# The place of the weighted sums in TensorE's step: a graph network with sorted edges

## The chip, the cores and the metric

The kernel runs on one core of a Trainium2 chip. The core has five engines that each run their own program in order and meet at semaphores: TensorE (PE, matrix products; its loads of the stationary operand are shown apart as PEld), VectorE (DVE), ScalarE (ACT), GpSimd (POOL) and SyncE (SP), which issues transfers. Times are microseconds on the device; the metric is the median time of the runs, lower is better.

## The reference

There are 12,500 nodes with 128 features and 200,000 edges sorted by their target `dst`; `src` is arbitrary. Two layers follow each other. The first sums the rows of the sources into each target and applies two dense layers. The second is attention over the edges of each target:

```python
def _L1_gnn_ref(x, edge_index, edge_type, edge_vector, gamma, beta, Wt, bt, Wq, bq, Wk, bk, Wv, bv):
    ...
    x_j = h[src]
    x_i = h[dst]
    t = gelu(concatenate([x_j, edge_vector], axis=1) @ Wt + bt)
    q = x_i @ Wq + bq
    k = t @ Wk + bk
    attn = sum(k * q, axis=-1, keepdims=True) * edge_type / d_sqrt
    m = segment_max(attn, dst)
    e = exp(attn - m[dst])
    s = segment_sum(e, dst)
    a = e / (s[dst] + EPS_SM)
    msg = a * (t @ Wv + bv)
    aggr = segment_sum(msg, dst)
    return residual + gelu(aggr)
```

## The kernel before

The edges are cut into 98 chunks of 2048; a chunk is 16 columns of 128 edges, four quads of four columns. The first sweep (`gin_sweeps`) makes the first layer and, for each node, the row that the second layer gathers (`source_rows`: the node's part of `@ Wt`). The second sweep (`attention_sweeps`), from some 2070 us of the span on, is where the change lies. It runs once over the chunks; a maximum that rises later fades the sums made before it.

The work of a chunk is spread over several steps. In step f, each engine works for the chunks f, f-1 (`mid`), f-2 (`late`), f-3 (`last`) and f-4 (`e`), in the order that its `step` function is written in; `over_stages` calls it for each step, and the middle of the sweep is a hardware loop of four steps.

- POOL gathers the 16 columns of source rows of a chunk into one of four buffers `t` (`gather_chunk`, line 514), one indirect DMA each. Before a chunk it waits until its list of indices is in, and until the sums of the chunk four back are done (`t_used`), since they read the buffer.
- PE, for each quad of chunk f: `turn_rows` (1132, 1136) transposes the gathered rows into the bank `pre_ps` and adds the edges' part. It waits for the quad's gathers and for ACT's Gelu of the quad before, which reads that bank (`tT_sb`). `turn_gelu` (1145) turns the Gelu's result back, `scores` (1159) multiplies it with the keys of a window of nodes.
- Between the quads PE serves the older chunks: `totals` of `last` (1202) behind quad 0; `turn_scores` of `mid` (1167), which turns DVE's window maxima, behind quad 1's rows; `spread_maxima` (1175) and `end_products` (1212, 1213) behind quad 2; and at the end of the step `spread_running` (1181), which spreads the running maxima of `mid` over the partitions, and `sums` of `late` (1188, 1189, 1193): 16 products of the rows `t` with the exponentials `e_hot`, in 32 matmuls, into `sum_ps`, after two matmuls that clear the banks.
- DVE, in this order: `add_sums` of `last`; the mask of f (`misses`, 440); `block_maxima` (1371) and `raise_maxima` (1390) of `mid`; `below_maxima` (1405), which waits for 1181; `end_sum`; `score` of f (up to the window maxima, 1351); `pair_sums` of `mid`.
- ACT, in this order: the four Gelus (1256) and copies (1260) of f; `exps` of `mid` (1270), which waits for 1405; `take` of `last` (1280, 1281). Exp and Gelu each load their table first, so there are two table loads a step.
- SP loads the edges' features, keys, weights and fades, each when the work that used the buffer is done.

Rows with L456, L466 or `ISA` are register loads and small instructions of the sequencer. The functions that the diff touches, and what calls them:

Of the kernel before, what the change touches and what calls it, by code (L numbers as in the profile page):

```python
# [75 lines left out]
def wait(eng, sem, value):  # L76

    if isinstance(value, int) and value <= 0:
        return
    eng.wait_ge(sem, value)  # L80
# [373 lines left out]
def load_offsets(eng, regs, g, c):  # L454

    eng.load(regs, g["offset"][0:1, bass.ds(c * BPC, BPC)])  # L456
# [7 lines left out]
def inside(eng, reg):  # L464

    return eng.snap(reg, min_val=0, max_val=SPAN - WIN)  # L466
# [501 lines left out]
def attention_sweeps(nc, a, g, arow, qk, ck, fades, first, res, span):  # L968
# [4 lines left out]
    with ExitStack() as ctx:  # L973
# [74 lines left out]
        with nc.Fori(0, span + 1, WIN):  # L1048
            with nc.Block() as block:
# [72 lines left out]
                def _(pe):  # L1122
                    spread_starts(pe, g, w, capped, bank)

                    def turn_rows(f, q):
                        c, h, j = f.c, f.h, f.j
                        if not f.last or q < QUADS - 1:
                            wait(pe, gathered[f.k][q], 64 * (f.g + 1))
                        if q > 0:
                            wait(pe, s["tT_sb"], QUADS * c + q)  # L1130
                        for k in range(4):
                            pe.matmul(pre_ps[:, k * P:(k + 1) * P], t[f.k][:, 4 * q + k, :], g["ident"][:, :], is_transpose=True,  # L1132
                                      start=(k == 0), stop=False, skip_group_check=True)
                        if q % 2 == 0:
                            wait(pe, ev_in[q // 2], 16 * (c + 1))
                        pe.matmul(pre_ps[:, :], w_edge[:, :], evT[q // 2][:, 512 * (q % 2):512 * (q % 2 + 1)],  # L1136
                                  start=False, stop=True, skip_group_check=True).then_inc(s["pre_ps"], 1)

                    def turn_gelu(f, q):
                        c = f.c  # L1140
                        if q == QUADS - 1:
                            wait(pe, s["tT_sb"], QUADS * (c + 1))
                        wait(pe, s["t_sb"], QUADS * c + q)
                        for k in range(4):
                            mm = pe.transpose(t_ps[:, k * P:(k + 1) * P], tT[q % 2][:, k * P:(k + 1) * P], g["ident"][:, :])  # L1145
                        mm.then_inc(s["t_ps"], 1)

                    def scores(f, q):

                        c, h, j = f.c, f.h, f.j
                        if q == 0:
                            wait(pe, qw_in[j], 32 * (h + 1))
                            wait(pe, s["prod"], c)
                        for n in range(4 * q, 4 * q + 4):
                            if n % SUB == 0:
                                off = inside(pe, pe_regs[f.k][n // SUB])
                            o = 512 * (n // half) + (n % half) * WIN
                            mm = pe.matmul(sc_ps[:, o:o + WIDE], tT[q % 2][:, (n % 4) * P:(n % 4 + 1) * P],  # L1159
                                           qw[j][:, bass.ds(off, WIDE)], start=True, stop=True)  # L1160
                        mm.then_inc(s["sc_q"], 1)

                    def turn_scores(bk):
                        c = bk.c
                        wait(pe, s["xm"], c + 1)
                        for k in range(BPC // 2):
                            mm = pe.transpose(xm_bank[0:2 * WIN, k * P:(k + 1) * P], xm[:, k * 2 * WIN:(k + 1) * 2 * WIN],
                                              g["ident"][:, :])
                        mm.then_inc(s["xm_ps"], 1)

                    def spread_maxima(bk):
                        c = bk.c
                        wait(pe, s["bm"], c + 1)
                        for k in range(BPC // 2):
                            mm = pe.transpose(row_bank[0:1, k * 2 * WIN:(k + 1) * 2 * WIN], bm[:, k:k + 1],  # L1175
                                              g["ident"][0:2 * WIN, 0:2 * WIN])
                        mm.then_inc(s["bm_ps"], 1)
# [5 lines left out]
                    def sums(bk):  # L1183
                        c, h, j = bk.c, bk.h, bk.j
                        wait(pe, s["e_hot"], c + 1)
                        wait(pe, s["sadded"], c)
                        wait(pe, s["miss"], c + 3 if bk.base is not None else min(c + 3, NCH))
                        pe.matmul(sum_ps[:, 0:QSPAN], zeros[0:1, 0:P], zeros[:, :], start=True, stop=True, skip_group_check=True)
                        pe.matmul(tot_ps[0:33, 0:SPAN], zeros[0:1, 0:33], zeros[:, 0:SPAN], start=True, stop=True, skip_group_check=True)
                        offs = [inside(pe, reg) for reg in pe_regs[bk.k]]  # L1190
                        for b, off in enumerate(offs):
                            for k in range(b * SUB, (b + 1) * SUB):
                                mm = pe.matmul(sum_ps[:, bass.ds(off, WIDE)], t[bk.k][:, k, :], e_hot[j][:, k, :],  # L1193
                                               start=False, stop=True, skip_group_check=True)
                            if (b + 1) % (BPC // PARTS) == 0:
                                mm.then_inc(s["t_used"], 1)

                    def totals(bk):
                        wait(pe, s["pairs"], bk.c + 1)
                        for b, reg in enumerate(pe_regs[bk.k]):  # L1200
                            off = inside(pe, reg)
                            mm = pe.matmul(tot_ps[0:33, bass.ds(off, WIN)], g["ones"][:, 0:33], pairs[:, b, :],
                                           start=False, stop=True, skip_group_check=True)
                        mm.then_inc(s["sums_ps"], 1)

                    def end_products(e):
                        c = e.c
                        wait(pe, s["took"], 2 * (c + 1))
                        if e.at is not None and e.at >= NCH - 3:
                            pe.wait_ge(s["end_sum"], c)  # L1210
                        for k in range(MT):
                            pe.matmul(end_ps[:, k, :], tc[:, k * P:(k + 1) * P], wv[:, :], start=True, stop=False)  # L1212
                            mm = pe.matmul(end_ps[:, k, :], own_total[:, k * P:(k + 1) * P], bv[32:33, :], start=False, stop=True)  # L1213
                        mm.then_inc(s["end_ps"], 1)

                    def step(f, mid, late, last, e):
                        if f:
                            if f.at != 0:
                                load_offsets(pe, pe_regs[f.k], g, f.c)
                            turn_rows(f, 0)  # L1220
                        if last:
                            totals(last)
                        if f:
                            turn_rows(f, 1)
                            if f.at == 0:
                                pe.wait_ge(w["tables"], 7)
                                load_offsets(pe, pe_regs[f.k], g, f.c)
                            turn_gelu(f, 0)
                            scores(f, 0)
                        if mid:  # L1230
                            turn_scores(mid)
                        if f:
                            turn_rows(f, 2)
                            turn_gelu(f, 1)
                            scores(f, 1)
                        if mid:
                            spread_maxima(mid)
                        if e:
                            end_products(e)
                        if f:  # L1240
                            turn_rows(f, 3)
                            turn_gelu(f, 2)
                            scores(f, 2)
                            turn_gelu(f, 3)
                            scores(f, 3)
                        if mid:
                            spread_running(mid)
                        if late:
                            sums(late)
                    over_stages(pe, step, 5, 2 * PEEL)  # L1250

                @block.scalar
# [237 lines left out]
```

## Time and profile before

| what | value |
|---|---|
| median of 3 runs | 4100.69 us (4095.62 to 4102.67) |
| profiled execution, its own time | 4094.38 us |
| its span, first to last instruction | 4092.7 us |
| PE busy in 2100 to 4050 us | 1830.61 of 1950 us |
| POOL busy in 2100 to 4050 us | 1480.79 |
| DVE busy in 2100 to 4050 us | 1262.28 |
| ACT busy in 2100 to 4050 us | 926.28 |

A timeline row gives the start in the span, the duration of the instructions that it merges, the engine, the line in the kernel, and in brackets how long the engine stood idle before it and what ended that.
### The profile page before, as it was taken

What the parts mean: (1) busy time and instruction counts of PE and PEld (TensorE: products, weight loads), DVE (VectorE), ACT (ScalarE), POOL (GpSimd) and SP (SyncE); (2) the same over time, 40 slices, a digit from 0 to 9 for tenths busy, and PEclk for the clock granted to TensorE, in tenths of its full rate; (3) what the DMA queues carried; (4) which work ended last, traced back from release to release, by engine and by line L of the source; (5) the groups of instructions that cost most, each with busy time, mean ns of one, the idle gap of its engine ahead of it and who ended that gap; (6) DMA issues with size and microseconds to landing.
All of it is one profiled execution on the core that took longest, in us unless ns stands there. A gap on an engine that the chain in (4) does not pass through costs nothing. (4 is left out here: it accounts for less than half of the span.)

```text
span 4092.7 us, 75295 instructions
## 1 busy us (share of the span) xinstructions
PE 3299.3 (81%) x19146; PEld 2580.3 (63%) x19147; DVE 1932.8 (47%) x6898; ACT 1591.4 (39%) x3225; POOL 3032.3 (74%) x3332
## 2 busy tenths in 40 slices
PE   1488777767766777777669999999999999999998
PEld 1366555555555555555557777777777777777776
DVE  6333222222222222222246666666666666666665
ACT  5433222222222222222244444444444444444443
POOL 6667777777777777777667777777777777777773
PEclk5555555565556555555679999999999999999998
DMA  5222222222222222222244444444444444444442
GB/s 165 78 83 83 78 78 77 78 78 78 78 78 78 78 81 79 79 79 78 74 124 138 141 138 138 138 140 135 143 138 138 138 138 138 141 138 141 138 146 74
DMA packets 390065, 446.29 MB, mean 109 GB/s; under 512 B 111768, under 2 KB 314734, under 8 KB 390000
## 3 DMA queue, kind: packets, MB, share of 16 engines
q1 hardware_dynamic: 276940, 233.83, 19.0%
q0 software_dynamic: 100096, 205.20, 17.9%
q10 hardware_dynamic: 12964, 6.53, 0.5%
q8 instruction: 25, 0.41, 0.0%
q14 instruction: 40, 0.33, 0.0%
HBM read 387.05 MB, written 58.21 MB: 109 GB/s over the span
## 5 line engine op out<-in xcount | busy, mean ns | idle before, releaser
L514 POOL DMA_INDIRECT attention_t<-source_rows,attention_idx x1548 | 1478.6, 955 | 457.1 <-issue 453.4
L514 POOL DMA_INDIRECT gin_hs<-h_rows,gin_idx x1500 | 1434.9, 957 | 443.7 <-issue 443.4
L698 PE MATMUL gin_sums<-gin_hot,gin_hs 128*128 128x40 f32 x3136 | 683.1, 412 | 0.0
L698 PEld LDWEIGHTS gin_sums<-gin_hot,gin_hs 128*128 128x128 f32 x3136 | 668.7, 328 | 22.4 <-issue 21.7
L1256 ACT ACTIVATE attention_tT<-attention_pre_ps 128x512 f32<-128x512 f32 x392 | 234.0, 597 | 884.8 <-PE attention_pre_ps L1136 884.8
L1136 PE MATMUL attention_pre_ps<-attention_evT,attention_w_edge 128*128 128x512 f32 x784 | 417.4, 615 | 0.0
L1159 PE MATMUL attention_sc_q<-attention_qw,attention_tT 128*128 x3136 | 412.4, 275 | 0.0
L1159 PEld LDWEIGHTS attention_sc_q<-attention_qw,attention_tT 128*128 128x128 f32 x3136 | 390.9, 196 | 0.0
L1193 PE MATMUL attention_sum_ps<-attention_e_hot,attention_t 128*128 128x96 f32 x3136 | 379.4, 280 | 0.0
L692 PE MATMUL gin_sums<-gin_zeros 1*128 1x264 bf16 x98 | 36.2, 370 | 425.0 <-DMA gin_hs<-h_rows,gin_idx 299.0
L1193 PEld LDWEIGHTS attention_sum_ps<-attention_e_hot,attention_t 128*128 128x128 f32 x3136 | 363.3, 194 | 12.4 <-issue 0.5
L926 DVE TENSOR_TENSOR acc<-acc,gin_sums 128x264 f32 x98 | 42.1, 430 | 683.9 <-PE gin_sums L698 681.5
L1132 PE MATMUL attention_pre_ps<-ident,attention_t 128*128 128x128 f32 x1568 | 255.5, 286 | 124.4 <-DMA attention_t<-source_rows,attention_idx 117.1
L692 PEld LDWEIGHTS gin_sums<-gin_zeros 1*128 1x128 bf16 x98 | 9.6, 98 | 495.0 <-issue 495.0
L804 ACT ACTIVATE gin_n_zT<-gin_c_bank,eps 128x256 f32<-128x256 f32 x98 | 46.3, 473 | 694.6 <-PE gin_c_bank L716 694.1
L1145 PEld LDWEIGHTS attention_t_ps<-ident,attention_tT 128*128 128x128 f32 x1568 | 196.0, 145 | 175.2 <-issue 165.6
L1390 DVE TENSOR_TENSOR attention_lines<-attention_lines,attention_row_bank 1x40 f32 x784 | 144.3, 184 | 332.6 <-issue 133.9
L1132 PEld LDWEIGHTS attention_pre_ps<-ident,attention_t 128*128 128x128 f32 x1568 | 174.8, 145 | 167.7 <-issue 124.6
L1405 DVE TENSOR_TENSOR attention_masked<-attention_masked,attention_row_bank 128x80 f32<-128x80 f32 x784 | 126.2, 230 | 273.4 <-PE attention_row_bank L1181 273.1
L1145 PE MATMUL attention_t_ps<-ident,attention_tT 128*128 128x128 f32 x1568 | 247.1, 282 | 0.0
L1260 ACT ACTIVATE attention_t<-attention_t_ps 128x512 f32<-128x512 f32 x392 | 232.7, 594 | 25.3 <-PE attention_t_ps L1145 24.8
L492 ACT ACTIVATE gin_m_std<-gin_m_mv,ln_eps 128x2 f32<-128x2 f32 x294 | 85.2, 290 | 339.0 <-DVE gin_m_mv L486 338.5
(186 smaller groups left out, 5101.6 us busy)
## 6 DMA issues: line engine op xcount, KB each, us to landing
attention_evT<-in_edge_attr_cols SPq DMA_DIRECT2D x196, 512.0 KB
attention_t<-source_rows,attention_idx POOLq DMA_INDIRECT x1548
gin_hs<-h_rows,gin_idx POOLq DMA_INDIRECT x1500, 2.5
attention_qw<-qk_cols SPq DMA_DIRECT2D x98, 160.0 KB
attention_cw<-qk_bias_cols SPq DMA_DIRECT2D x98, 132.0 KB
attention_fade<-fades SPq DMA_DIRECT2D x98, 132.0 KB
gin_x<-in_x SPq DMA_DIRECT2D x98, 128.0 KB
residual_rows<-gin_r SPq DMA_DIRECT2D x98, 128.0 KB, 2.0
```

What stands on the lines that cost most here:

```text
L492: act.activation(m["std"][:, :], m["mv"][:, :, 1], ACT.Sqrt, bias=g["ln_eps"][:, 0:1]).then_inc(s["std"], 1)
L514: gp.indirect_dma_start(out=out[:, k, :], out_offset=None, in_=rows[:, :], compute_op=op, in_offset=bass.IndirectOffsetOnAxis(ap=idx[:, k: ...
L698: mm = pe.matmul(sums[j][:, bass.ds(off, WIN)], hs[bk.k][:, k, :], hot[j][:, k, :], start=False, stop=True, skip_group_check=True)
L1132: pe.matmul(pre_ps[:, k * P:(k + 1) * P], t[f.k][:, 4 * q + k, :], g["ident"][:, :], is_transpose=True, start=(k == 0), stop=False, skip_g ...
L1136: pe.matmul(pre_ps[:, :], w_edge[:, :], evT[q // 2][:, 512 * (q % 2):512 * (q % 2 + 1)], start=False, stop=True, skip_group_check=True).th ...
L1145: mm = pe.transpose(t_ps[:, k * P:(k + 1) * P], tT[q % 2][:, k * P:(k + 1) * P], g["ident"][:, :])
L1159: mm = pe.matmul(sc_ps[:, o:o + WIDE], tT[q % 2][:, (n % 4) * P:(n % 4 + 1) * P], qw[j][:, bass.ds(off, WIDE)], start=True, stop=True)
L1193: mm = pe.matmul(sum_ps[:, bass.ds(off, WIDE)], t[bk.k][:, k, :], e_hot[j][:, k, :], start=False, stop=True, skip_group_check=True)
L1256: act.activation(tT[q % 2][:, :], pre_ps[:, :], ACT.Gelu).then_inc(s["tT_sb"], 1)
L1260: act.activation(t[f.k][:, 4 * q:4 * q + 4, :].rearrange("p k d -> p (k d)"), t_ps[:, :], ACT.Copy).then_inc(s["t_sb"], 1)
L1390: v.tensor_tensor(some, some, row_bank[0:1, b * WIN:(b + 1) * WIN], ALU.max).then_inc(s["raised"], 1)
L1405: v.tensor_tensor(masked[j][:, cols, :], masked[j][:, cols, :], row_bank[:, bass.ds(off, WIN)].unsqueeze(1).to_broadcast([P, SUB, WIN]), A ...
```

## The change

In PE's step, the call of `sums` for the chunk two steps back moves from the end of the step to the middle: behind `end_products`, ahead of quad 3. What it does and what it waits for stay as they are. No other engine's program differs.

```diff
--- before.py
+++ after.py
@@ -1237,6 +1237,8 @@
                             spread_maxima(mid)
                         if e:
                             end_products(e)
+                        if late:
+                            sums(late)
                         if f:
                             turn_rows(f, 3)
                             turn_gelu(f, 2)
@@ -1245,8 +1247,6 @@
                             scores(f, 3)
                         if mid:
                             spread_running(mid)
-                        if late:
-                            sums(late)
                     over_stages(pe, step, 5, 2 * PEEL)
 
                 @block.scalar
```

The two places are on PE, in the second sweep; the names in brackets are the semaphores that an instruction waits for, some under the name of an earlier owner of the same semaphore. First the middle of a step, from the second half of `end_products` on, before:

```order
L1212 MATMUL attention_xm_bank<-attention_wv,attention_tc 128x129
L1213 MATMUL attention_xm_bank<-attention_bv,attention_lines 128x129
L1132 MATMUL attention_pre_ps<-ident,attention_t 128x128 [waits attention_a_tT_sb,attention_gathered_1_3]
L1132 MATMUL attention_pre_ps<-ident,attention_t 128x128 x3
L1136 MATMUL attention_pre_ps<-attention_evT,attention_w_edge 128x512
L1145 MATMUL attention_t_ps<-ident,attention_tT 128x128 [waits head_tables_ready]
L1145 MATMUL attention_t_ps<-ident,attention_tT 128x128 x3
```

and now, at the same place:

```order
L1212 MATMUL attention_xm_bank<-attention_wv,attention_tc 128x129
L1213 MATMUL attention_xm_bank<-attention_bv,attention_lines 128x129
L1188 MATMUL attention_sum_ps<-attention_zeros 128x320 [waits head_latest_ready,head_zero_ready,head_ones_ready]
L1189 MATMUL attention_tot_ps<-attention_zeros 33x264
L466 ISA
L1193 REGISTER_ALU
L1193 MATMUL attention_sum_ps<-attention_e_hot,attention_t 128x96 x2
```

Quad 3's transposes (1132), with their waits for the gathers and for the Gelu, now stand behind the sums (1193) and behind the three semaphores that 1188 waits for. Second the end of a step, from the last scores on, before:

```order
L466 ISA
L1159 MATMUL attention_sc_q<-attention_qw,attention_tT 128x96 x2
L1181 MATMUL attention_row_bank<-attention_lines,ones 128x264 [waits head_steps_ready]
L1188 MATMUL attention_sum_ps<-attention_zeros 128x320 [waits head_latest_ready,head_zero_ready,head_ones_ready]
L1189 MATMUL attention_tot_ps<-attention_zeros 33x264
L466 ISA
L1193 REGISTER_ALU
L1193 MATMUL attention_sum_ps<-attention_e_hot,attention_t 128x96 x2
L1193 ISA
```

and now, with the next chunk's quad 0 behind it:

```order
L1159 MATMUL attention_sc_q<-attention_qw,attention_tT 128x96 x2
L466 ISA
L1159 MATMUL attention_sc_q<-attention_qw,attention_tT 128x96 x2
L1181 MATMUL attention_row_bank<-attention_lines,ones 128x264 [waits head_steps_ready]
L456 TENSOR_LOAD places
L1132 MATMUL attention_pre_ps<-ident,attention_t 128x128 [waits attention_gathered_2_0]
L1132 MATMUL attention_pre_ps<-ident,attention_t 128x128 x3
L1136 MATMUL attention_pre_ps<-attention_evT,attention_w_edge 128x512 [waits attention_ev_in_0]
```

Line 1181 is now the last matmul of the step: the next chunk's quad 0 follows it at once, where before the sums stood between the two.

## Rows read from the trace of the kernel before

**Rows 1.** Waits of 2500 to 3500 us: engine, line waited for.

```profile
engine line waited for: us in total, times, longest us
...
POOL attention_t L514 <- issue: 231.9, 786, 0.3
...
DVE attention_masked L1405 <- PE attention_row_bank L1181: 140.2, 49, 3.4
...
PE attention_pre_ps L1132 <- DMA attention_t<-source_rows,attention_idx: 56.9, 38, 3.0
```

**Rows 2.** Groups of instructions on POOL, 2500 to 3500 us.

```profile
line engine op names shapes xcount | busy us, mean ns | idle before us <-releasers
...
L514 POOL DMA_INDIRECT attention_t<-source_rows,attention_idx x792 | 757.5, 956 | 233.8 <-issue 231.9 <-DMA attention_idx<-in_src_chunks 1.8
...
L508 POOL TENSOR_TENSOR spare<-ones 1x1 f32<-1x1 f32 x50 | 9.4, 188 | 0.8
```

**Rows 3.** Timeline of PE: line 1181 in the first and the 97th step.

```profile
start us, us, engine line op out<-in xcount [idle before <-releaser]
...
2104.85 0.71 PE L1181 MATMUL attention_row_bank<-attention_lines,ones 1*128 1x264 f32 x2
...
4045.76 0.71 PE L1181 MATMUL attention_row_bank<-attention_lines,ones 1*128 1x264 f32 x2
```

**Rows 4.** Timeline of PE in one step (full clock), around 3001 to 3023 us.

```profile
3001.43 0.60 PE L1132 MATMUL attention_pre_ps<-ident,attention_t 128*128 128x128 f32 x4
...
3003.58 0.66 PE L1132 MATMUL attention_pre_ps<-ident,attention_t 128*128 128x128 f32 x4
...
3009.28 0.44 PE L1175 MATMUL attention_row_bank<-ident,attention_bm 80*1 80x80 f32 x4
...
3015.37 0.71 PE L1181 MATMUL attention_row_bank<-attention_lines,ones 1*128 1x264 f32 x2
...
3015.92 0.29 PE L1188 MATMUL attention_sum_ps<-attention_zeros 1*128 1x320 bf16 x1
...
3020.00 0.60 PE L1132 MATMUL attention_pre_ps<-ident,attention_t 128*128 128x128 f32 x4
...
3022.15 0.66 PE L1132 MATMUL attention_pre_ps<-ident,attention_t 128*128 128x128 f32 x4
```

**Rows 5.** Timeline of DVE in the same step.

```profile
3016.20 1.35 DVE L1405 TENSOR_TENSOR attention_masked<-attention_masked,attention_row_bank 128x80 f32<-128x80 f32 x8 [2.71 <-PE attention_row_bank L1181]
...
3025.85 0.82 DVE L440 TENSOR_TENSOR attention_miss<-attention_tot_ps,rel 128x640 f32<-128x640 f32 x1
...
3026.59 0.68 DVE L1371 TENSOR_REDUCE attention_bm<-attention_xm_bank 80x4 f32<-80x512 f32 x1
```

**Rows 6.** Timeline of ACT in the same step.

```profile
3017.58 0.74 ACT L1270 ACTIVATE attention_e_hot<-attention_masked 128x640 f32<-128x640 f32 x1 [0.65 <-DVE attention_masked L1405]
...
3018.91 0.42 ACT L1280 ACTIVATE attention_tc<-acc 128x256 f32 x1 [0.58 <-issue]
...
3019.35 0.42 ACT L1281 ACTIVATE attention_lines<-rows 1x256 f32 x1
...
3019.78 1.28 ACT L1256 ACT_TABLE_LOAD   x1
...
3021.50 0.60 ACT L1256 ACTIVATE attention_tT<-attention_pre_ps 128x512 f32<-128x512 f32 x1 [0.44 <-PE attention_pre_ps L1136]
```

**Rows 7.** Timeline of PE: first and last long wait, and two quads.

```profile
2137.55 0.66 PE L1132 MATMUL attention_pre_ps<-ident,attention_t 128*128 128x128 f32 x4 [2.60 <-DMA attention_t<-source_rows,attention_idx]
...
3552.53 0.65 PE L1132 MATMUL attention_pre_ps<-ident,attention_t 128*128 128x128 f32 x4 [1.27 <-DMA attention_t<-source_rows,attention_idx]
...
3554.32 1.03 PE L1159 MATMUL attention_sc_q<-attention_qw,attention_tT 128*128 x8
...
3593.78 1.05 PE L1132 MATMUL attention_pre_ps<-ident,attention_t 128*128 128x128 f32 x4 [2.54 <-DMA attention_t<-source_rows,attention_idx]
...
3597.18 1.08 PE L1159 MATMUL attention_sc_q<-attention_qw,attention_tT 128*128 x8
...
3977.24 0.65 PE L1132 MATMUL attention_pre_ps<-ident,attention_t 128*128 128x128 f32 x4 [2.32 <-DMA attention_t<-source_rows,attention_idx]
```

**Rows 8.** Windows: busy time of the engines, then granted clock, DMA share, GB/s.

```profile
core 0: us, PE busy (x) PEld busy (x) DVE busy (x) ACT busy (x) POOL busy (x), PEclk, DMA share, GB/s
...
3595.00:3600.00 5.00, 5.00 (x27) 3.41 (x25) 0.73 (x4) 1.19 (x2) 3.92 (x6) 0.77 0.17 48
...
2100.00:4050.00 1950.00, 1830.61 (x13437) 1454.74 (x13438) 1262.28 (x4049) 926.28 (x1536) 1480.79 (x1627) 0.98 0.46 138
```

**Rows 9.** Timeline of PE in the drain: one run of sums.

```profile
4061.75 6.93 PE L1193 MATMUL attention_sum_ps<-attention_e_hot,attention_t 128*128 128x96 f32 x32
```

## Prediction

> **What bounds the kernel now.** I read the second sweep alone, since the first one is not touched. The waits of its middle come first [rows 1]: over 1000 us GpSimd (POOL), which gathers the source rows, waits for nothing but its own issue, 231.9 us in 786 pieces of at most 0.3 us. TensorE (PE) waits for those gathers 38 times, 56.9 us in all; VectorE (DVE) waits 140.2 us for the running maxima that PE spreads at line 1181, in 49 waits, one a chunk. The reader sees one engine without slack and two with some. The groups give the rate [rows 2]: 792 gathers in 1000 us, 1.263 us each with the small L508 between chunks, so 16 of them make 20.20 us a chunk. The timeline gives the step as it is: line 1181 runs once a chunk, and between its first row and the row of the last gathered chunk's step there are 96 steps, (4045.76 - 2104.85) / 96 = 20.22 us each [rows 3]. So the sweep goes at the gathers' pace.
>
> How much faster PE could go is read in one step without a wait for a gather [rows 4]: quad 0 starts at 3001.43, and the next chunk's at 3020.00, 18.57 us. That leaves PE 20.22 - 18.57 = 1.65 us a step. Any lengthening of PE's own turn beyond 1.65 us makes PE the bound.
>
> **The change part by part.** Nothing is added or removed: on PE 32 matmuls of line 1193 and the two clearing matmuls (1188, 1189) move from behind line 1181 to ahead of quad 3. From 1188's start at 3015.92 to the next quad 0 at 3020.00 they hold PE 4.08 us [rows 4]. PE issues no DMA there, and SyncE, ScalarE (ACT), DVE and POOL run the same programs. What moves is when PE reaches what now stands behind: quad 3 and, above all, line 1181, which DVE waits for each step.
>
> Call T the end of line 1181 in the step shown, 3015.37 + 0.71 = 3016.08 [rows 4]. Two loops start at T, and each comes back to T one step later.
>
> The loop by ACT. DVE subtracts the spread maxima at 3016.20 (1.35 us) [rows 5]; ACT exponentiates from 3017.58 for 0.74, copies from 3018.91 and again until 3019.78, then loads the Gelu table, 1.28 us, to 3021.06 [rows 6]. Only then can it take the next chunk's quad 0. In the shown step it is free 0.44 us before its input comes (3021.50). From T that is 4.98 us, the Gelu of 0.60 ends at T + 5.58, and quad 1, which needs the PSUM bank that this Gelu reads, can start at T + 5.64 (it starts 0.05 behind the Gelu in the row: 3022.15 after 3022.10) [rows 4, 6]. From quad 1 to the end of line 1181 PE needs 3016.08 - 3003.58 = 12.50 us [rows 4]. Before, 5.64 + 12.50 = 18.14 us: below PE's own 18.57, because the 4.08 us of sums lay inside the first part, beside DVE's and ACT's work. After, the sums lie in the second part: 5.64 + 12.50 + 4.08 = 22.22 us.
>
> The loop by DVE. From T it subtracts, adds a bias to the scores, masks and reduces them, adds the sums of an older chunk, makes the next mask and reduces the block maxima without a wait, until 3026.59 + 0.68 = 3027.27, T + 11.19 [rows 5]. PE's line 1175 needs that. With 0.1 us to hand it over, and 3016.08 - 3009.28 = 6.80 us from 1175's start to T [rows 4], before: 18.09 us; after, with the sums behind 1175: 22.17 us. The two loops come out alike, and I take 22.2 us for the step: 3.6 over PE's own turn, 2.0 over the gathers' pace. The cover that is lost is exactly the 4.08 us.
>
> The moved waits. The sums wait for their exponentials (made at the end of the step before), for the older chunk's sums to be added, and for the mask (L440), because it reads a spare corner of the bank that is cleared. L440 ends at 3025.85 + 0.82 = 3026.67, T + 10.59 [rows 5]; PE reaches the sums behind 1175 and the end products, at T + 13 or so. So they should not wait; queued behind them would be quad 3. POOL's release of a row buffer comes earlier, and it does not wait for one now [rows 1], so nothing is gained there. SyncE's loads follow quad 3 and are used at the same distance from T as before, so I cost them at nothing.
>
> The clock. The lost 3.6 us are one wait. PE would do quad 0 and the totals after T (quad 0 to quad 1 is 2.15 us, 3020.00 to 3022.15 [rows 4], and it starts 0.16 ahead of T, as 1188 did), so it stands from T + 2.0 to T + 5.6. In the sweep before, PE has 35 waits of over 2 us for gathers, none longer than some 3.0 [rows 1]; the first and the last are shown [rows 7]. After 20 of them the matmuls run at half speed for a while. One such: after 2.54 us idle, from quad 2's first transpose to its scores takes 3597.18 - 3593.78 = 3.40 us, where it takes 3554.32 - 3552.53 = 1.79 at full clock [rows 7], and the granted clock of 3595 to 3600 is 0.77, part at 2.4 and part at 1.2 GHz, where the sweep has 0.98 [rows 8]. So one fall costs 1.61 us, and now on the path, since PE is the bound. With a wait longer than any before I expect it more often than 20 in 35 (0.92 us a step) and at most each step (1.61 us); I take three steps in four, 1.2 us.
>
> The Trainium skill (TensorE: Matmul & The Clock Gate, section on HAM oscillation) says that a loop in which every turn has a long wait between its matmuls falls back to the low clock each turn. By that rule the clock's term would be 1.61 us in each step, which is rival 1 below. This case's trace shows the fall behind 20 of 35 shorter waits.
>
> The sum against the profiled execution's own time, 4094.4 us (span 4092.7): 22.2 + 1.2 = 23.4 us a step, 3.2 over 20.22, times 96 steps is 307 us, so 4401. The drain behind the last gathered chunk, where one run of sums takes 6.93 us at the low clock [rows 9], keeps its work in nearly the same chain: between -7 and +7 us, taken as nothing. The median of the runs stands 6 us above the profiled execution, so I forecast 4407. This case's own range goes from 0.92 us (22.2 + 0.92 = 23.1 us, 4380) to nearly 1.61 us of clock (4446): 4375 to 4440.
>
> **The rivals.** (1) The clock falls in each step. For it: the waits are longer than any before, and they come once a turn, each at the same place. 22.2 + 1.61 = 23.8 us, 3.6 over 20.22, times 96: 4094.4 + 346 + 6 = 4446. Against it: waits of nearly 3 us left the clock up. (2) The loops lengthen and the clock stays up. For it: 15 of the 35 waits left no mark, and a steady beat could fall well each time. Then 96 x 2.0 = 190 us: 4291. (3) No change. If ACT's copies or DVE's work could slip out of the loop, PE's turn would stay under 20.2 us and the gathers would hide it: 4101. Against it: these engines run in program order and their programs are the same; 2.0 of the 3.6 us would have to vanish. (4) Faster. The earlier sums free a row buffer a quarter of a step earlier; were POOL held by that, its chunks would start earlier. Its price is what the step has beyond POOL's rate: 20.22 - 20.20 = 0.02 us x 96, with at most 7 us in the drain: 4092 at best; it decides only if PE's turn stays below 20.2. Against it: POOL shows no wait for a buffer [rows 1]. (5) Worse. PE waits a second time in the step, at line 1175, whose loop is only 0.05 us shorter than ACT's, and the clock falls behind both: 22.2 + 3.2 = 25.4 us, + 500 us, 4600; in half of the steps 4520.
>
> **How the numbers follow.** The forecast 0.45, a fall in each step 0.22, clock up 0.13, worse 0.09, no change 0.07, faster 0.04 (half of it within 0.2%). With 0.2% (8 us) as what a measurement of this kernel can tell from none, faster than 4092 has 0.02, within it 0.09, slower 0.89. The range reaches down to the case of the steady clock, 4280, and up past a fall in each step, 4475; it leaves out no change at one end and two falls a step at the other.
>
> **What would show it.** Right: PE's waits for the Gelu (L1256) at line 1132, once a chunk and some 3.5 us, in place of those for gathers; line 1181 every 23 to 24 us; POOL idle some 3 us a chunk until its row buffer is free; DVE no longer waiting for 1181 but PE for DVE; the granted clock of the sweep below 0.98, around 0.9. Clock wrong: the same waits with every matmul at full speed and 22.2 us a step. Wrong altogether: line 1181 still every 20.2 us and POOL without a wait; then a part of ACT's or DVE's loop that I read as fixed is not.

## The result, and the profile after

The changed kernel takes 4405.68 us (4396.49 to 4408.30, 8 runs), the kernel before 4101.12 us (4095.52 to 4104.47, 8 runs): a ratio of 1.0741 (95% interval 1.0729 to 1.0752). The span of the profiled execution went from 4092.7 to 4404.0 us, 311.3 more.

The chain that ended last, by engine, first of before, then of after:

```profile
POOL 32%; issue 12%; PE 4%; DMA 1%; DVE 0%; SPq 0%; POOLq 0%; DVEq 0%; ACT 0%; ACTq 0%
```

```profile
PE 39%; ACT 5%; issue 3%; ACTq 2%; DVE 2%; DVEq 1%
```

The sweep that hung on POOL's gathers hangs on PE and ACT now. Where the engines wait, in the middle of the second sweep (engine, line, what for, then us in total, times, longest), after:

```profile
engine line waited for: us in total, times, longest us
...
DVE attention_masked L1405 <- PE attention_row_bank L1181: 280.0, 43, 6.5
...
POOL attention_t L514 <- issue: 219.9, 685, 0.9
...
PE attention_pre_ps L1132 <- ACT attention_tT L1256: 151.4, 43, 3.6
...
POOL spare L508 <- DMA attention_idx<-in_src_chunks: 118.2, 43, 3.8
```

Against [rows 1]: PE waits no more for gathers; once a chunk it waits for the Gelu, 151.4 / 43 = 3.5 us. POOL, which waited for nothing, stands 118.2 / 43 = 2.7 us a chunk, for its list of indices. DVE waits 280.0 / 43 = 6.5 us for line 1181, where it was 2.9.

Line 1181 in its first step and in the step of the last gathered chunk, 96 steps on, against [rows 3]:

```profile
2111.44 0.71 PE L1181 MATMUL attention_row_bank<-attention_lines,ones 1*128 1x264 f32 x2
...
4355.69 0.71 PE L1181 MATMUL attention_row_bank<-attention_lines,ones 1*128 1x264 f32 x2
```

(4355.69 - 2111.44) / 96 = 23.38 us a step, 3.16 more than 20.22: 303 of the 311 us. The sweep begins 6.6 us later (2111.44 against 2104.85; in the ten kernels below this row lies anywhere from 2102 to 2115, so no cause can be read from it) and the drain behind the last row is 1.4 us longer (4404.0 - 4355.69 = 48.3, before 46.9). One step, of all engines, against [rows 4 to 6]:

```profile
2999.63 0.71 PE L1181 MATMUL attention_row_bank<-attention_lines,ones 1*128 1x264 f32 x2
...
3000.46 1.27 DVE L1405 TENSOR_TENSOR attention_masked<-attention_masked,attention_row_bank 128x80 f32<-128x80 f32 x8 [6.51 <-PE attention_row_bank L1181]
...
3003.96 1.28 ACT L1256 ACT_TABLE_LOAD   x1
...
3005.13 0.18 POOL L508 TENSOR_TENSOR spare<-ones 1x1 f32<-1x1 f32 x1 [2.80 <-DMA attention_idx<-in_src_chunks]
...
3005.26 0.60 ACT L1256 ACTIVATE attention_tT<-attention_pre_ps 128x512 f32<-128x512 f32 x1
...
3005.91 0.66 PE L1132 MATMUL attention_pre_ps<-ident,attention_t 128*128 128x128 f32 x4 [3.43 <-ACT attention_tT L1256]
...
3008.25 1.86 PE L1159 MATMUL attention_sc_q<-attention_qw,attention_tT 128*128 x8
...
3012.39 1.03 PE L1159 MATMUL attention_sc_q<-attention_qw,attention_tT 128*128 x8
...
3013.25 0.44 PE L1175 MATMUL attention_row_bank<-ident,attention_bm 80*1 80x80 f32 x4
...
3019.00 0.60 PE L1132 MATMUL attention_pre_ps<-ident,attention_t 128*128 128x128 f32 x4
...
3023.15 0.71 PE L1181 MATMUL attention_row_bank<-attention_lines,ones 1*128 1x264 f32 x2
```

T is 2999.63 + 0.71 = 3000.34. DVE, ACT and its table load follow T at the distances of before, within 0.1 us; the Gelu that starts at 3005.26 ends at T + 5.52, and quad 1 starts at T + 5.57, 3.43 us after PE was ready. The first scores behind the wait (3008.25) take 1.86 us, where the next block of the same kind (3012.39) takes 1.03: the clock has fallen. The windows show it (busy time of PE, PEld, DVE, ACT, POOL, then granted clock, DMA share, GB/s):

```profile
3005.00:3010.00 5.00, 4.09 (x19) 3.43 (x20) 4.78 (x9) 2.04 (x4) 3.48 (x5) 0.71 0.29 69
...
2100.00:4350.00 2250.00, 1905.34 (x13430) 1518.11 (x13429) 1273.32 (x4031) 928.89 (x1530) 1486.52 (x1633) 0.94 0.40 120
```

0.71 in the five us behind the wait, part at 2.4 and part at 1.2 GHz, and 0.94 over the sweep, where [rows 8] have 0.98. From the sixth step on, 78 of 91 steps have such a fall and take 23.66 us in the mean; 13 have none and take 21.93, though PE waits at least 3.43 us for the Gelu in each of the 91. A fall costs 1.73 us.

### The profile page after: what moved, and what is told of

It reads as the page before. It is cut to its first block, busy times and chain, and to the rows that moved or that the text cites. A ratio compares the mean times of both kernels' runs of the same rounds, so it can differ in the third digit from the quotient of the medians.

```text
span 4404.0 us, 75295 instructions
## 1 busy us (share of the span) xinstructions
PE 3379.9 (77%) x19146; PEld 2646.0 (60%) x19147; DVE 1946.3 (44%) x6898; ACT 1597.8 (36%) x3225; POOL 3038.2 (69%) x3332
## 4 chain that ended last, share of the span: by engine, by line
PE 39%; ACT 5%; issue 3%; ACTq 2%; DVE 2%; DVEq 1%
PE attention_sum_ps L1193 8%; PE attention_sc_q L1159 8%; PE attention_pre_ps L1136 7%; PE attention_t_ps L1145 5%; PE attention_pre_ps L1132 4%; ACT L1256 3%; PE attention_xm_bank L1213 2%; PE attention_xm_bank L1212 2%; PE attention_row_bank L1181 1%; DVE attention_masked L1405 1%; ACT attention_tT L1256 1%; ACTq L432 1%; PE attention_xm_bank L1167 1%; ACTq L1274 1%; ACT attention_lines L1281 1%
## 5 line engine op out<-in xcount | busy, mean ns | idle before, releaser
L698 PEld LDWEIGHTS gin_sums<-gin_hot,gin_hs 128*128 128x128 f32 x3136 | 668.7, 328 | 22.3 <-issue 21.7
L1136 PE MATMUL attention_pre_ps<-attention_evT,attention_w_edge 128*128 128x512 f32 x784 | 456.7, 668 | 0.0
L1159 PE MATMUL attention_sc_q<-attention_qw,attention_tT 128*128 x3136 | 442.4, 289 | 0.0
L1159 PEld LDWEIGHTS attention_sc_q<-attention_qw,attention_tT 128*128 128x128 f32 x3136 | 425.5, 211 | 0.0
L1145 PEld LDWEIGHTS attention_t_ps<-ident,attention_tT 128*128 128x128 f32 x1568 | 217.4, 158 | 203.2 <-issue 193.6
L1145 PE MATMUL attention_t_ps<-ident,attention_tT 128*128 128x128 f32 x1568 | 273.9, 304 | 0.0
L508 POOL TENSOR_TENSOR spare<-ones 1x1 f32<-1x1 f32 x195 | 35.9, 184 | 326.0 <-DMA attention_idx<-in_src_chunks 251.3
```

The costliest lines, as they stand in the source:

```text
L698: mm = pe.matmul(sums[j][:, bass.ds(off, WIN)], hs[bk.k][:, k, :], hot[j][:, k, :], start=False, stop=True, skip_group_check=True)
```

## The experiments

All ten further kernels, with the mean step from line 1181's rows as above, and the usual length of a step without a fall of the clock, read from the same rows. Ratios are to the kernel before, on the same chip in the same series, whose medians were 4091 to 4111 us.

| kernel | us | ratio (interval) | mean step | step without a fall |
|---|---|---|---|---|
| sums at the end, ahead of 1181 | 4451.36 | 1.0857 (1.0836 to 1.0877) | 23.86 | 22.3 (one step) |
| half of the sums moved | 4110.73 | 1.0025 (1.0013 to 1.0036) | 20.36 | 20.2 |
| three quarters moved | 4234.47 | 1.0348 (1.0331 to 1.0365) | 21.69 | 21.1 |
| changed, matmuls in the wait | 4272.99 | 1.0421 (1.0400 to 1.0441) | 21.99 | 22.0 |
| changed, 1181 ahead of quad 3 | 4441.45 | 1.0831 (1.0813 to 1.0849) | 23.77 | 22.1 |
| changed, no table loads | 4356.43 | 1.0642 (1.0624 to 1.0660) | 22.93 | 21.8 |
| both of the last two | 4128.37 | 1.0096 (1.0079 to 1.0113) | 20.47 | 19.9 |
| the same, matmuls in the wait | 4130.09 | 1.0064 (1.0046 to 1.0081) | 20.38 | 19.9 |
| before, 12 gathers a chunk | 3933.58 | 0.9600 (0.9584 to 0.9616) | 18.58 | 18.57 |
| changed, 12 gathers a chunk | 4396.13 | 1.0725 (1.0707 to 1.0743) | 23.34 | 21.95 |

### The middle of the step, or the order against line 1181?

```diff
 # the kernel before, end of PE's step
+                        if late:
+                            sums(late)
                         if mid:
                             spread_running(mid)
-                        if late:
-                            sums(late)
```

> The kernel before, with one swap: the weighted sums stay at the end of TensorE's step but stand ahead of line 1181 in place of behind it; quad 3 is where it was. Theory A (what was lost is the cover of 4.08 us behind line 1181): both loops are as in the changed kernel, 22 us a step and the clock falling in most, so 4380 to 4430 us, and TensorE waits some 3.5 us a chunk for ScalarE's Gelu at line 1132. Theory B (what costs is that quad 3, its loads and the list of the next gathers come later): quad 3 is not delayed, so 4101 us.

It took 4451 us. PE's wait in its middle, as for the changed kernel:

```profile
PE attention_pre_ps L1132 <- ACT attention_tT L1256: 147.9, 42, 3.6
```

That is 3.5 us a chunk for the Gelu, though quad 3 stands where it stood. So the cost lies in what stands ahead of line 1181, and theory B falls. The time is 21 us above theory A's range: from the sixth step on, each of its steps has a fall of the clock (23.9 us), where the changed kernel is spared one in seven, and its own turn is some 0.4 us longer. The last rests on one late step of 22.33 us, whose fall lies ahead of the end of the Gelu, where PE has time to spare: the granted clock is 0.50 from 4355 to 4358.3 us and 1.00 from there to 4374.

### Half of the sums, and three quarters

```diff
                         if late:
-                            sums(late)
+                            sums(late, 0, 4)
...
                         if mid:
                             spread_running(mid)
+                        if late:
+                            sums(late, 4, BPC)
```

> The changed kernel with half of the sums moved back: the two clearing matmuls and four of the eight blocks ahead of quad 3 (0.44 + 3.64/2 = 2.26 us), the other four behind line 1181. Theory A (a step is the longer of the gathers' 20.22 us and of 18.14 us plus what stands ahead of line 1181): 18.14 + 2.26 = 20.4 us or a little less, at the gathers' pace, so 4095 to 4125 us, and no gain or loss to speak of. Theory C (each moved matmul costs its share): half of the 304 us, 4253 us.

4110.73 us, 0.25% above before: theory A's number, and theory C's 4253 falls. PE's wait for the Gelu:

```profile
PE attention_pre_ps L1132 <- ACT attention_tT L1259: 86.2, 50, 1.8
```

1.7 us a chunk, as long as the 1.65 us that PE has to spare. Most steps take 20.1 to 20.3 us, so the loop has just reached the gathers' pace, and the nine steps in which the clock falls (eight near 21.9 us, one of 25.1) are enough for the 9 us. Then with `6` in place of both `4`s:

> The changed kernel with a quarter of the sums moved back: the clearing matmuls and six of eight blocks ahead of quad 3 (0.44 + 2.73 = 3.17 us), two behind line 1181. From the half (20.17 us with 2.26 moved) and the whole (21.96 with 4.08, clock up), theory A reads a loop of 17.9 us plus what is moved: 21.1 us in steps without a fall of the clock, and a wait for the Gelu of 2.6 us a chunk, long enough for falls in some steps: 4183 us with none, 4270 with 20 of 35, 4340 with one in each. If it were proportional from the half on, without a floor at the gathers' pace: no different from this by the steps, so the steps decide: 21.1 us.

```profile
PE attention_pre_ps L1132 <- ACT attention_tT L1259: 122.7, 47, 2.7
```

4234.47 us, the wait 2.6 us, steps without a fall 20.98 to 21.17. With 0 us moved ahead the gathers' pace hides all; with 2.26, 3.17 and 4.08 us the step is 20.2, 21.1 and 21.9: what is moved, plus 17.9 us. Falls come in 37% of the steps ((21.69 - 21.06) / 1.7; counted, in 33 of 91), between theory A's two cases.

### The clock by itself

```diff
                         if last:
                             totals(last)
+                        if f and last:
+                            wait(pe, s["t_sb"], QUADS * f.c)
+                            for _ in range(12):
+                                pe.matmul(t_ps[:, 0:WIDE], g["ident"][:, :], g["ident"][:, 0:WIDE], start=True, stop=True)
```

> The changed kernel with twelve matmuls more in each step, behind the totals, where TensorE waits for the Gelu; nothing reads what they write, and at full clock they take some 2.8 of the 3.6 us. Theory A with the clock as a term of its own: the clock stays up, the step is the 21.9 us that the steps without a fall have, 1.45 us less than the mean of 23.38, so 4405 - 96 x 1.45 = 4266 us (4255 to 4290). If the clock is no part of it, or the added work lengthens the step: 4405 us or more.

4272.99 us, and the granted clock of 2110 to 4000 us, the last figure but two, is 1.00:

```profile
2110.00:4000.00 1890.00, 1825.72 (x14042) 1507.70 (x14043) 1126.15 (x3601) 822.35 (x1367) 1336.70 (x1469) 1.00 0.44 128
```

PE's wait for the Gelu is down to 30.3 / 45 = 0.7 us:

```profile
PE attention_pre_ps L1132 <- ACT attention_tT L1260: 30.3, 45, 0.8
```

More work in each step, and 133 us less time: with PE busy in the wait the clock does not fall once in these steps. Of the 91 steps from the sixth on, 89 take 21.87 to 22.09 us. So of the 304 us that the change costs, some 170 are the longer loop (21.99 - 20.22 = 1.77 us, 96 times) and some 133 the falls.

### Two loops, cut one at a time

Line 1181 behind the sums, ahead of quad 3, frees DVE's loop:

```diff
                         if late:
                             sums(late)
+                        if mid:
+                            spread_running(mid)
                         if f:
                             turn_rows(f, 3)
...
-                        if mid:
-                            spread_running(mid)
```

> The changed kernel with line 1181 also ahead of quad 3, right behind the sums; quad 3 is the end of the step. This takes 4.4 us out of VectorE's loop, which comes to some 19 us, and leaves ScalarE's, since ScalarE still has its last copy, two table loads, the exponentials and two copies between the end of quad 3 and the next Gelu: some 21.9 us. Theory A (either loop alone is enough): 4370 to 4410 us, with the wait for the Gelu as in the changed kernel. Theory D (it is line 1181 and VectorE behind it that decide): gathers' pace, 4101 us.

```profile
PE attention_pre_ps L1132 <- ACT attention_tT L1256: 151.2, 42, 4.1
...
DVE attention_masked L1405 <- PE attention_row_bank L1181: 103.1, 42, 2.5
```

DVE's wait falls from 6.5 to 2.5 us a chunk, PE's wait for the Gelu stays (3.6 us): ScalarE's loop alone holds the step at 22.1 us, and theory D falls. The 31 us above theory A's range are falls again: steps of some 23.6 to 24.2 us nearly every time (87 of 91 have a fall), where I had counted on some without.

This kernel leaves the exponentials out (a Gelu stands in their place), so that there is no table to load between the Gelus, which shortens ACT's loop:

```diff
-                        act.activation(fade_row[:, :], mdiff[:, :], ACT.Exp).then_inc(s["fade"], 1)
+                        act.activation(fade_row[:, :], mdiff[:, :], ACT.Gelu).then_inc(s["fade"], 1)
...
-                        act.activation(e_hot[j][:, :, 0:WIN], masked[j][:, :, :], ACT.Exp).then_inc(s["e_hot"], 1)
+                        act.activation(e_hot[j][:, :, 0:WIN], masked[j][:, :, :], ACT.Gelu).then_inc(s["e_hot"], 1)
```

> The changed kernel with Gelu in place of both Exps on ScalarE, which leaves the exponentials out of the computation and with them both table loads of a step. ScalarE's loop loses the 1.28 us of the Gelu's load (the other load lies ahead of line 1181's end): 20.7 us. VectorE's loop is as it was, 22.0. Theory A (two loops of like length): the step stays at 21.9 us without falls, TensorE waits less for the Gelu (2.3 us) and now 1.2 us at line 1175 for VectorE; 4260 us, up to 4350 with falls of the clock. Theory E (ScalarE's loop alone decides): 20.7 us, 4145 us and a little more for falls.

```profile
PE attention_pre_ps L1132 <- ACT attention_tT L1256: 98.3, 44, 2.3
...
PE attention_row_bank L1175 <- DVE attention_bm L1371: 16.6, 25, 0.7
```

The wait for the Gelu is 2.2 us in place of 3.5, and a new one stands at line 1175, for DVE's block maxima: 0.7 us in every second step. Steps without a fall take 21.6 to 21.9 us: DVE's loop holds them there, theory E falls. The time is 6 us above the range; the falls are as many as in the changed kernel (in 78 of 91 steps), but some of them now come behind line 1175.

Both together:

> The same without table loads (exponentials left out), and line 1181 ahead of quad 3, behind the sums: both loops are cut, ScalarE's to some 19.5 us and VectorE's to some 19. Theory A: below the gathers' 20.22 us, so the gathers set the pace again, 4095 to 4115 us, though the sums stand ahead of quad 3. If the place ahead of quad 3 costs by itself: 4200 us or more.

```profile
PE attention_pre_ps L1132 <- ACT attention_tT L1256: 46.8, 49, 1.2
...
PE attention_row_bank L1175 <- DVE attention_bm L1371: 8.7, 36, 0.3
```

The steps without a fall come down to 19.8 to 19.95 us, below the gathers' pace, with the sums ahead of quad 3 all the same: the place costs nothing by itself. But the kernel stays 1% above before (1.0096, where theory A's range reaches 1.003). Of its steps 27 in 91 have a fall, and the 96 steps take 24 us more than before ((20.47 - 20.22) x 96). Timeline of PE in one of them:

```profile
3014.28 0.66 PE L1132 MATMUL attention_pre_ps<-ident,attention_t 128*128 128x128 f32 x4 [1.03 <-ACT attention_tT L1256]
...
3020.30 0.44 PE L1175 MATMUL attention_row_bank<-ident,attention_bm 80*1 80x80 f32 x4 [0.16 <-DVE attention_bm L1371]
...
3020.93 0.48 PE L1213 MATMUL attention_xm_bank<-attention_bv,attention_lines 1*128 1x129 f32 x2
...
3022.39 5.44 PE L1193 MATMUL attention_sum_ps<-attention_e_hot,attention_t 128*128 128x96 f32 x32
```

The last waits ahead of the slow sums (5.44 us in place of 3.81) are 1.03 us, eight us earlier, and 0.16 us at line 1175. To see whether the 1.0 us is the cause, four of the idle matmuls were put into it:

> The kernel with both loops cut (exponentials and table loads left out, line 1181 ahead of quad 3), which came out 1.0096 of the kernel before in place of 1.00, with four matmuls more in the 1.0 us that TensorE still waits for the Gelu; nothing reads them. Theory F (its rest is the falls of the clock, 26 in the sweep's middle, each some 1.6 us, and they go with the wait for the Gelu): no falls, the gathers' pace, 0.997 to 1.003 of the kernel before. Theory G (the falls there come from something else, such as the short wait at line 1175 and the products of one row behind it): the falls stay and so does 1.01.

```profile
PE attention_pre_ps L1132 <- DMA attention_t<-source_rows,attention_idx: 6.8, 11, 1.2
...
PE attention_row_bank L1175 <- DVE attention_bm L1375: 4.6, 21, 0.3
```

PE waits for nothing of note now, in the middle of the sweep, and still the clock falls 13 times from 2300 to 3105 us; behind that the gathers set the pace and it falls no more until 3979. The time is 1.0064 of before: neither theory's number. Of the 30 us by which its profiled span exceeds that of before (4122.7 against 4092.7), 15 lie in the steps; 10 lie ahead of the first row of line 1181 (2115.11) and 4 behind the last gathered chunk. The wait for the Gelu is not the cause of these falls. What stands ahead of them is the wait at line 1175; one of the 13, with the slow sums behind it:

```profile
2886.64 0.44 PE L1175 MATMUL attention_row_bank<-ident,attention_bm 80*1 80x80 f32 x4 [0.30 <-DVE attention_bm L1375]
...
2888.73 5.44 PE L1193 MATMUL attention_sum_ps<-attention_e_hot,attention_t 128*128 128x96 f32 x32
```

Each of the 13 has such a wait, of 0.14 to 0.30 us, two to three us ahead of it, and of these waits there are only seven between 3215 and 4030 us. No kernel took them away by themselves, so the cause stays open.

### What the gathers allow

Three gathers a quad in place of four, in the kernel before and in the changed one (the fourth column's rows are left out):

```diff
-                            wait(pe, gathered[f.k][q], 64 * (f.g + 1))
+                            wait(pe, gathered[f.k][q], 48 * (f.g + 1))
...
-                                             cols=range(4 * q, 4 * q + 4))
+                                             cols=range(4 * q, 4 * q + 3))
```

> The kernel before with three gathers in each quad in place of four (the fourth column's rows are left out), so that POOL needs some 15.2 us a chunk. Theory A (before, the gathers set the pace and TensorE has 1.65 us a step to spare): the step falls to TensorE's own turn, 18.6 us, so 4101 - 96 x 1.64 = 3944 us (3935 to 3975). If the gathers were not the bound: 4101 us.

Line 1181 (here 1183) in three steps that follow each other:

```profile
3009.44 0.71 PE L1183 MATMUL attention_row_bank<-attention_lines,ones 1*128 1x264 f32 x2
...
3028.01 0.71 PE L1183 MATMUL attention_row_bank<-attention_lines,ones 1*128 1x264 f32 x2
...
3046.58 0.71 PE L1183 MATMUL attention_row_bank<-attention_lines,ones 1*128 1x264 f32 x2
```

18.57 us from one to the next, 0.960 of the time: the turn that the prediction read from one step without a wait is what PE does when nothing holds it.

> The changed kernel with the same fewer gathers. Theory A (the loops through ScalarE and VectorE set the pace, not the gathers nor their later index list): the same 23.4 us a step as with all gathers, 4405 us (4385 to 4425). Theory B (the gathers start later, behind an index list that comes later, and that is the cost): at least a third of the 304 us goes, 4300 us or less.

```profile
L514 POOL DMA_INDIRECT attention_t<-source_rows,attention_idx x514 | 494.6, 962 | 164.5 <-issue 164.5
...
L508 POOL TENSOR_TENSOR spare<-ones 1x1 f32<-1x1 f32 x43 | 7.9, 183 | 336.3 <-DMA attention_idx<-in_src_chunks 336.3
```

The changed kernel takes 1.0725 of before, where it took 1.0741 with all gathers: no difference that the intervals can tell. POOL's hold in front of a chunk (L508) grows to 336.3 us in 43 chunks, all for the index list: a quarter fewer gathers become idle time. The later list costs nothing; theory B falls here too.

No run beats the kernel before at the whole computation. Its pace is that of 16 gathers, and no order of PE's step that was tried came out below it.

## Why the prediction came out, step by step

- **The bound before** (the gathers, 1.65 us to spare): shown. With fewer gathers the step is 18.57 us; with 2.26 us moved the wait eats the 1.65 and the time hardly moves.
- **The two loops, 22.2 us**: the mechanism is shown, by cutting either (steps without a fall still 21.8 to 22.1 us) and both (19.9 us, and the loss gone but for 1%). The term was 0.3 us too long: 21.93 us. 0.07 of it is T to quad 1 (5.57 for 5.64). The rest is in the moved block. From line 1175 to quad 3, before:

```profile
3011.16 0.66 PE L1132 MATMUL attention_pre_ps<-ident,attention_t 128*128 128x128 f32 x4
```

  That is 3011.16 - 3009.28 = 1.88 us, and 5.96 with the 4.08 that I added; after, it is 3019.00 - 3013.25 = 5.75. Behind the end products the block costs 0.21 us less than behind line 1181.
- **The clock, 1.2 us a step**: the mechanism is shown by the twelve matmuls (clock 1.00, 133 us less). The size was low: 78 falls in 91 steps of 1.73 us each, 1.48 us, where I took three in four of 1.61. 21.93 + 1.48 = 23.4, and 22.2 + 1.2 = 23.4: the sum met the time because the two errors have opposite signs, which is luck. The Trainium skill (TensorE: Matmul & The Clock Gate, section on HAM oscillation) says that a loop with a long wait in every turn falls back to the low clock each turn; by that rule the term would have been 1.73. This trace lies between, with 13 steps spared; the kernel with the sums just ahead of 1181 has a fall in each of its 91 steps. A long wait at 2116 us was left out of the 35; with it 21 of 36 had a fall, the same share.
- **The 6 us between the profiled execution and the median**: not there after the change (4405.65 and 4405.68). In its place the sweep began 6.6 us later, which the sum did not have. That the total came within 2 us of 4407 is luck here too.
- **The moved waits cost nothing**: as read; line 1188 shows no wait.
- **POOL idle until its row buffer is free**: wrong. It waits for its index list. SyncE issues that list behind a store, which waits for DVE's end sum, which stands behind line 1181's maxima in DVE's order:

```profile
3001.65 0.41 DVE L1426 TENSOR_TENSOR attention_rr<-attention_xm_bank,attention_rr 128x256 f32<-128x256 f32 x1
...
3002.29 0.41 SPq L1092 DMA_DIRECT2D out_rows<-attention_rr  x1
...
3003.29 0.34 SPq L1062 DMA_DIRECT2D attention_idx<-in_src_chunks  x1
```

  I had named the buffer alone, since the wait for the list was 1.8 us in 1000 [rows 2]. The time does not hang on it, as the fewer gathers show.
- **DVE no longer waiting for 1181, but PE for DVE**: wrong in both halves. PE does not wait at line 1175 in the changed kernel; it does once ACT's loop is cut. DVE waits 6.5 us a step for 1181, since PE's end products, sums and quad 3 all lie between the maxima and 1181. A loop over two engines leaves each idle while the other works; the sum used that, the sign did not.
- **The drain**: 1.4 us, inside the bound of 7.

## What to carry to other kernels

In a step that each engine runs in order, the work between a value that others wait for and the place where their answer is needed is cover. Before a block is moved, add up the loop out of that value and back, on every engine that it passes, and see on which side of it the block stands; here the same 4.08 us were free on one side, and on the other made a step of 17.9 us plus what is moved, of which all above the gathers' 20.2 us is paid. Where a wait of TensorE recurs each turn, price the clock with it: here it was 133 of 304 us, and idle matmuls in the wait took it back.

## What the runs showed of the hardware

The falls of the clock do not need long waits. Before, 20 of 35 waits of over 2 us were followed by one; with 1.7 us a step they came in about one step of ten. In the two kernels with both loops cut they came with 1.0 us, and even with no wait of over 0.3 us ahead of them, in rows in which PE reads as busy, with the narrow products of lines 1175, 1213, 1188 and 1189 in front.

Whether these products are the cause was not tried, but the traces say that they are not enough. From the ninth step on, each fall of this kind (24 and 13 in these two kernels, 34 in the one without table loads alone) has a wait of over 0.1 us at line 1175 just ahead of the products. The changed kernel with matmuls in the wait has the same products in the same order and no wait there, and not one fall. In the two kernels the steps lost 24 and 15 us against before, 0.6 and 0.4% of the time, and the falls made at most that.
